# Decoder layer: another order of the start-up and of the first attention steps

**Trace summary.** One profiled execution on the slowest core, in us unless ns is written; L12 is line 12 of the kernel. 1 busy time (PEld: TensorE's weight loads), 2 busy tenths in 40 slices (PEclk: granted clock), 3 DMA queues, 4 the chain that ended last, 5 costly groups with the idle time before them and its releaser, 6 DMA issues. The chain is left out here.

```text
span 1029.0 us, 24694 instructions
## 1 busy us (share of the span) xinstructions
PE 924.6 (90%) x9038; PEld 612.5 (60%) x9038; DVE 778.5 (76%) x1511; ACT 627.3 (61%) x1598; POOL 485.7 (47%) x404
## 2 busy tenths in 40 slices
PE   0459989999999999999999599989889959999997
PEld 0447767777777777777776255555555534444443
DVE  6679989999677777867676398888988866866544
ACT  2368878878666666666666287877878723343200
POOL 1558868888622232223222244545545438964000
PEclk9989999999999999999999799999999988999999
DMA  8745554552212232313100130111011004431011
GB/s 322 244 148 167 161 191 150 165 159 85 66 40 84 97 119 75 94 42 105 43 12 32 42 123 27 43 38 38 5 41 41 17 11 125 141 92 52 1 41 42
DMA packets 46792, 90.59 MB, mean 88 GB/s; under 512 B 6048, under 2 KB 12064, under 8 KB 46688
## 3 DMA queue, kind: packets, MB, share of 16 engines
q1 hardware_dynamic: 45008, 87.76, 27.0%
q10 hardware_dynamic: 1680, 1.44, 0.4%
HBM read 84.82 MB, written 4.36 MB: 87 GB/s over the span
## 5 line engine op out<-in xcount | busy, mean ns | idle before, releaser
L462 PE MATMUL pj<-keep_xt_hi,keep_weights 128*128 128x128 f16 x2560 | 232.6, 221 | 28.6 <-PEq L68 12.0
L462 PEld LDWEIGHTS pj<-keep_xt_hi,keep_weights 128*128 128x128 f16 x2560 | 196.7, 99 | 49.2 <-issue 42.4
L462 PE MATMUL pj<-keep_xt_lo,keep_weights 128*128 128x128 f16 x1280 | 224.5, 221 | 0.0
L815 POOL TENSOR_TENSOR rot<-by_cos,by_sin 128x640 f32<-128x640 f32 x64 | 108.3, 1692 | 234.1 <-DVE by_sin L569 234.1
L532 PE MATMUL oacc<-keep_weights,c_hi 128*128 128x512 f16 x512 | 152.3, 379 | 2.2 <-DVE c_lo L678 2.2
L742 ACT ACTIVATE by_sin<-pj 64x256 f32<-64x256 f32 (+1 forms) x256 | 110.4, 431 | 40.4 <-PE pj L462 35.5
L462 PEld LDWEIGHTS pj<-keep_xt_lo,keep_weights 128*128 128x128 f16 x1280 | 126.6, 99 | 0.0
L1306 POOL TENSOR_TENSOR p_q<-p_q,q_rcp 128x512 f32<-128x512 f32 x64 | 66.7, 1043 | 99.5 <-DVE q_rcp L1141 97.7
L767 ACT ACTIVATE probs<-probs,neg_max 128x64 f32<-128x64 f32 x256 | 85.9, 336 | 27.4 <-DVE neg_max L658 22.9
L532 PE MATMUL oacc<-keep_weights,c_lo 128*128 128x512 f16 x256 | 97.0, 379 | 0.0
L854 POOL TENSOR_SCALAR keep_below<-keep_raw,keep_thr 128x512 bf16<-128x512 f32 x44 | 78.7, 1800 | 26.6 <-DVE keep_ternary L862 25.5
(11 more groups left out here) (216 smaller groups left out, 2399.9 us busy)
## 6 DMA issues: line engine op xcount, KB each, us to landing
keep_weights<-in_w_int SPq DMA_DIRECT2D x28, 640.0 KB, 5.6
keep_raw<-in_ffn_w SPq DMA_DIRECT2D x48, 256.0 KB, 2.7
keep_ffn_in<-scale_scratch SPq DMA_DIRECT2D x30, 256.0 KB, 3.5
keep_ffn_in<-in_ffn_w SPq DMA_DIRECT2D x24, 256.0 KB, 3.7
keep_wqk_lo<-scale_scratch SPq DMA_DIRECT2D x15, 256.0 KB, 4.3
keep_x_out<-scale_scratch SPq DMA_DIRECT2D x14, 256.0 KB, 3.3
keep_wqk_hi<-in_ffn_w SPq DMA_DIRECT2D x12, 256.0 KB, 3.6
keep_wqk_lo<-in_ffn_w SPq DMA_DIRECT2D x12, 256.0 KB, 4.0
```

The source lines that it names most:

```text
L462: last = nc.tensor.matmul(pj[:, out:out + HD], w[:, g, k, at:at + HD], xs[:, k * P:(k + 1) * P], start=(k == 0 and part == 0), stop=(k == ...
L815: nc.gpsimd.tensor_tensor(rot[:].rearrange("p (b h q) -> p h b q", b=2, h=GH + 1), by_cos[:].rearrange("p (h b q) -> p h b q", h=GH + 1, b=2),
```

**Old kernel.**

| | us |
|---|---|
| median of 3 runs | 1030.24 (1029.59 to 1030.91) |
| profiled execution, its time | 1030.78 |
| profiled execution, its span | 1029.0 |
| PE busy | 924.6 (90%) |
| DVE busy | 778.5 (76%) |
| ACT busy | 627.3 (61%) |
| POOL busy | 485.7 (47%) |
| first projection starts | 31.45 |

**Computes.**

```python
def _dequant_matmul(x, qw, scales):                     # 4-bit integers, one scale per 128 rows
    w = (qw.astype(jnp.float32) - 8) * jnp.repeat(scales, 128, axis=0)
    return x @ w
q, k, v = (heads(_dequant_matmul(x, qw_n, scales_n)) for n in "qkv")   # 32 query heads, 8 kv heads of 128
q, k = rope(q), rope(k)
attn = softmax(causal(q @ k.T / sqrt(128)))
x = layernorm(x + _dequant_matmul(attn @ v, qw_o, scales_o))
x = layernorm(x + linear_cross_attention(x, ctx))       # not touched
x = layernorm(x + ternary_ffn(x))                       # not touched
```

**Change tried.**

- Tiles 0 to 3 get a power of two of their own, found in `prepare_block` from half of the columns. Tiles 4 to 7 get another: DVE takes their peak in step 1, PE and DVE spread it in steps 3 and 4. `alpha` and `beta` then exist once per half.
- Group 0's projection weights are scaled and split two units at a time. The scales are spread before the columns' peak is taken, and ACT stores the scaled scales before its first high halves. An ACT instruction ahead of these takes the table load.
- Only tile 0's columns are split in `prepare_block`. Tile 1's are split at the start of `attention_block`, tiles 2 and 3's in the middle of steps 0 and 1 on DVE and ACT, before the pieces, out of the staging area instead of copies.
- Integers are awaited by unit instead of by group, and fetched two units ahead.
- Four pieces instead of six are made before step 0, six instead of seven in step 0, six instead of three in step 1; three in each later step, as before.

The diff's core (the renamed counts, `alpha[half]` and `beta[half]` left out):

```diff
 # prepare_block, SP
-            for t in range(TILES):
-                sp.dma_start(stage[:, t, :], ins["x_t"][t]).then_inc(x_in if t < TILES // 2 else x_in2, 16)
+            for t in range(TILES // 2):
+                sp.dma_start(stage[:, t, :], ins["x_t"][t]).then_inc(x_in, 16)
...
             for k in range(1, KT):
-                sp.dma_start(landing(1, k), w_int[1, k]).then_inc(keep["group_in"][1], 16)
+                sp.dma_start(landing(1, k), w_int[1, k]).then_inc(keep["unit_in"][k], 16)
+            for t in range(TILES // 2, TILES):
+                sp.dma_start(stage[:, t, :], ins["x_t"][t]).then_inc(keep["xb_in"], 16)
 # prepare_block, DVE
+            def scale(p):
+                dve.wait_ge(w_in[2 * p], 32)
+                dve.wait_ge(w_in[2 * p + 1], 32)
+                pair = slice(2 * p, 2 * p + 2)
...
-            dve.wait_ge(x_in, 64)
-            peak_of(4, stage[:, 0:4, :].rearrange("p t c -> p (t c)"))
             widest(slice(0, 4), UNITS, 1)
             powers(slice(0, 4), fac[:, 5:9], sc_factors, 1)
+            dve.wait_ge(x_in, 64)
+            chain(peak_of(4, stage[:, 0:TILES // 2, :].rearrange("p t c -> p (t c)")))
+            nc.vector.tensor_scalar(peak[:, 4:5], peak[:, 4:5], TINY, None, ALU.max).then_inc(peaked, 1)
             scale(0)
-            dve.wait_ge(x_in2, 64)
-            chain(peak_of(5, stage[:, 4:8, :].rearrange("p t c -> p (t c)")))
...
             widest(slice(4, 5), P, 2)
             powers(slice(4, 5), fac[:, 9:10], x_scaled, 2)
-            for k in range(2, KT):
-                scale(k)
-            for k in range(KT):
-                dve.wait_ge(first_hi, k + 1)
...
+            low(0)
+            scale(1)
+            dve.wait_ge(first_xt_hi, 1)
+            # xt_lo of tile 0
+            low(1)
 # prepare_block, ACT
+            act.wait_ge(ident_in, 16)
+            nc.scalar.activation(warm[:], ident[:, 0:1], ACT.Copy)
+            act.wait_ge(sc_scaled, 4)
+            act.dma_start(sc_dram, sc[:]).then_inc(keep["sc_stored"], 16)
             act.wait_ge(sc_factors, 1)
             high(0)
-            high(1)
-            for t, home in ((2, keep["c_raw"]), (3, keep["x_raw"]), (4, keep["xt32"])):
-                act.dma_start(home[:], ins["x_t"][t]).then_inc(const_in, 16)
-            act.wait_ge(sc_scaled, 4)
-            act.dma_start(sc_dram, sc[:]).then_inc(keep["sc_stored"], 16)
-            high(2)
             act.wait_ge(x_scaled, 1)
-            for t in range(2):
+            # xt_hi of tile 0
-            high(3)
+            high(1)
 # attention_block, schedule
-        return 0 if n < -1 else min(PIECES, RING if n < 0 else 2 * RING + 1 + CUTN * n)
+        return 0 if n < -1 else min(PIECES, KT if n < 0 else KT + RING if n == 0 else KT + 3 * CUTN + CUTN * n)
...
-        return t - 2 if t < ROUND else FIRST - 3 if t == ROUND else t * GROUPS - 4
+        return t - 2 if 1 < t < ROUND else -1 if t == 1 else FIRST - 3 if t == ROUND else t * GROUPS - 4
 # attention_block, SP
-                if 0 < g < GROUPS - 1 and cut == CUTN - 1:
-                    if g + 1 == GROUPS - 1:
+                ahead = unit + 2
+                if cut == 0 and 2 * KT <= ahead < GROUPS * KT:
+                    to = ahead // KT
+                    if to == GROUPS - 1:
                         sp.wait_ge(scaled, KT)
-                    sp.dma_start(... w_int[g + 1, k]).then_inc(keep["group_in"][g + 1], 16)
+                    if to == GROUPS - 2:
+                        sp.wait_ge(xt_split, ROUND - 1)
+                        sp.wait_ge(xb_peaked, 1)
+                    sp.dma_start(... w_int[to, ahead % KT]).then_inc(keep["unit_in"][ahead % KT], 16)
 # attention_block, DVE
-                dve.wait_ge(keep["group_in"][g], 16 * KT)
+                if g == 0:
+                    dve.wait_ge(keep["o_in"], 16 * KT)
+                else:
+                    dve.wait_ge(keep["unit_in"][k], 16 * g)
...
+                if n == 1:      # few_late
+                    dve.wait_ge(keep["xb_in"], 16 * ROUND)
+                    nc.vector.tensor_reduce(peak_b[:], keep["stage"][:, ROUND:, :].rearrange("p t c -> p (t c)"), AX.X,
+                                            ALU.max, apply_absolute_value=True).then_inc(wqk_chain, 1)
...
+            fold(0)
+            split_low(1)
             for j in pieces_of(-1):
                 make(j)
...
                     rope(n, 1)
+                if n in split_at and split_at[n] < ROUND:
+                    split_low(split_at[n])
                 few(n)
 # attention_block, ACT
+            split_high(1)
             early = pieces_of(-1)
-            for j in early[0:KT]:
+            for j in early[0:2]:
                 high(j)
             copy_v(0)
-            for j in early[KT:]:
+            for j in early[2:]:
                 high(j)
...
                     swap(1)
+                if n in split_at and split_at[n] < ROUND:
+                    split_high(split_at[n])
```

More of the change, by code:

```diff
@@ L72, in prepare_block @@
         w32 = whole_group(GROUPS - 3)[:, 0:KT * PC].rearrange("p (k c) -> p k c", k=KT)
-        stage = whole_group(GROUPS - 2)[:, 0:TILES * KT * P].rearrange("p (t c) -> p t c", t=TILES)
-        peak = sb("peak", [P, 6], F32)
+        stage = keep["stage"]
+        peak = sb("peak", [P, 5], F32)
+        warm = sb("warm", [P, 1], F32)
         mx = sb("mx", [4, 1], F32)
@@ L79, in prepare_block @@
         w_in = [sem(f"first_w_in{k}") for k in range(KT)]
-        sc_in, const_in, ident_in, x_in, x_in2 = (sem(s) for s in (
-            "sc_in", "const_in", "ident_in", "x_in", "x_in2"))
+        sc_in, const_in, ident_in, x_in = (sem(s) for s in ("sc_in", "const_in", "ident_in", "x_in"))
         first_scaled, first_hi, first_xt_hi = (sem(s) for s in (
@@ L100, in _ @@
             for k in range(KT):
-                sp.dma_start(landing(GROUPS - 1, k)[:, PC:WC], w_int[0, k][:, PC:WC]).then_inc(keep["group_in"][0], 16)
-            sp.dma_start(landing(1, 0), w_int[1, 0]).then_inc(keep["group_in"][1], 16)
+                sp.dma_start(landing(GROUPS - 1, k)[:, PC:WC], w_int[0, k][:, PC:WC]).then_inc(keep["o_in"], 16)
+            sp.dma_start(landing(1, 0), w_int[1, 0]).then_inc(keep["unit_in"][0], 16)
             sp.wait_ge(keep["sc_stored"], 16)
@@ L151, in peak_of, with low @@
                                                apply_absolute_value=True)
[L153 to L156, removed]
+            def scale(p):
+                dve.wait_ge(w_in[2 * p], 32)
+                dve.wait_ge(w_in[2 * p + 1], 32)
+                pair = slice(2 * p, 2 * p + 2)
+                integers = weights[:, GROUPS - 1, pair].rearrange("p k r c -> p k (r c)").bitcast(I32)
+                nc.vector.scalar_tensor_tensor(out=w32[:, pair, :], in0=integers[:, :, 0:PC], scalar=-8.0,
+                                               in1=w32[:, pair, :], op0=ALU.add, op1=ALU.mult
+                                               ).then_inc(first_scaled, 1)
+            def low(p):
+                dve.wait_ge(first_hi, p + 1)
+                pair = slice(2 * p, 2 * p + 2)
+                for part, (a, b) in enumerate(blocks[:3]):
+                    last = nc.vector.scalar_tensor_tensor(
+                        out=weights[:, 0, pair, 1, a:b], in0=w32[:, pair, a:b], scalar=fac[:, 5 + part:6 + part],
+                        in1=weights[:, 0, pair, 0, a:b], op0=ALU.mult, op1=ALU.subtract)
+                chain(last)
             nc.vector.memset(ones[:], 1.0)
@@ L164, in _ @@
             nc.vector.tensor_scalar(peak[0:UNITS, 0:4], peak[0:UNITS, 0:4], TINY, None, ALU.max).then_inc(peaked, 1)
-            dve.wait_ge(x_in, 64)
-            peak_of(4, stage[:, 0:4, :].rearrange("p t c -> p (t c)"))
             widest(slice(0, 4), UNITS, 1)
             powers(slice(0, 4), fac[:, 5:9], sc_factors, 1)
+            dve.wait_ge(x_in, 64)
+            chain(peak_of(4, stage[:, 0:TILES // 2, :].rearrange("p t c -> p (t c)")))
+            nc.vector.tensor_scalar(peak[:, 4:5], peak[:, 4:5], TINY, None, ALU.max).then_inc(peaked, 1)
             scale(0)
-            dve.wait_ge(x_in2, 64)
-            chain(peak_of(5, stage[:, 4:8, :].rearrange("p t c -> p (t c)")))
-            chain(nc.vector.tensor_tensor(peak[:, 4:5], peak[:, 4:5], peak[:, 5:6], ALU.max))
-            nc.vector.tensor_scalar(peak[:, 4:5], peak[:, 4:5], TINY, None, ALU.max).then_inc(peaked, 1)
-            scale(1)
             widest(slice(4, 5), P, 2)
             powers(slice(4, 5), fac[:, 9:10], x_scaled, 2)
-            for k in range(2, KT):
-                scale(k)
-            for k in range(KT):
-                dve.wait_ge(first_hi, k + 1)
[L181 to L185, removed]
-            for t in range(2):
-                dve.wait_ge(first_xt_hi, t + 1)
-                chain(nc.vector.scalar_tensor_tensor(out=keep["xt_lo"][:, t, :], in0=stage[:, t, :], scalar=fac[:, 9:10],
```

(148 more changed lines are left out.)

**After the run.** The edit cost 0.51% of the run time.

| | median, us | runs |
|---|---|---|
| before | 1031.33 (1028.91 to 1033.52) | 15 |
| changed | 1035.63 (1033.24 to 1041.48) | 15 |

The ratio is 1.0051, with a 95% interval of 1.0037 to 1.0064: the change made the kernel slower, by 4.3 us between the medians.

A forecast was written before the change was run, and what follows sets the result against it. Early attention was held bound by no projection running until 31.42 us, then by PE waiting for DVE. Start-up was to win 4.4 us, steps 0 to 3 net 8; 1030.2 minus 8.5 was given as 1021.5 us, range 1016 to 1027.

The forecast's parts named there:

- Start-up: Before the first projection: DVE's chain of the first group ends last, at 26.7 us, first projection at 27, 4.4 us won.
- The gaps of PE before steps 1, 2 and 3: First part of attention: the 3.5 us integer wait falls to about 2 us; PE idles some 5 and 7 before steps 2, 3.
- The sum of DVE's work: Up to rope of step 3: DVE's work sums to about 37 us, with 4 or 5 us of waiting besides.
- The step that failed: Steps 0 to 3: DVE's work plus waiting lets step 4 start near 69 us instead of 76.5; net 8 us.
- sixteen pieces are still made by the end of step 1: Weight pieces in steps 0 and 1: their total by the end of step 1 stays at sixteen.
- Afterwards the gain is kept: After the early steps: three pieces a step as before, DVE 18.96 and PE 19.87 of 20 us busy, so the gain stays.
- The rival named: Integers fetched two units ahead, not four: DVE waits half a microsecond for some 24 units, time near 1034; slower 0.04.

**Why the prediction was wrong.**

It said 1021.5 us, in 1016 to 1027, and gave faster 0.90. The kernel became slower, 1035.63 against 1031.33 us.

**The main cause.** The change spreads the early pieces as four, six and six, where they were six, seven and three. DVE then makes six pieces in step 1, while POOL by its program makes their low halves only in step 2, behind rope. A piece holds its slot of the ring of scales until its low half is made, so all six slots are held, and none comes free between rope of step 1 and rope of step 2. DVE waits 6.7 and 4.6 us there, 11.3 us in all, in a loop of POOL's low half, SP's refetch and DVE's own queue, which goes on in order. With POOL making these six low halves one step earlier, and nothing else different, the changed kernel took 1025.4 us: 10.2 us less. With nine pieces in step 0 and three in step 1 it took 1026.3. With the four, six and six put alone into the kernel before, that took 1036.8 us against 1030.7, and showed the same two waits (6.1 and 4.3 us).

The kernel before had thirteen pieces made, and their low halves too, by the end of step 0, and only three in step 1, so the slots of step 2's pieces were free early. From its timeline:

```profile
53.84 1.15 POOL L805 TENSOR_TENSOR keep_weights<-keep_x_out,keep_weights 128x512 f16<-128x512 f32 x1 [0.69 <-DVE keep_ffn_in L557]
...
55.02 0.32 SPq L414 DMA_DIRECT2D keep_x_out<-scale_scratch  x1
...
68.86 0.69 DVE L557 SCALAR_TENSOR_TENSOR keep_x_out<-keep_weights,keep_x_out 128x512 f32<-128x512 int32 x1
```

The scales of step 2's first piece were refetched at 55.02, 13.8 us ahead of their use at 68.86, and DVE did not wait. In the changed kernel they were refetched at 61.76, when DVE already stood.

**Start-up: right.** Expected was DVE's chain of the first group as what ends last, at 26.7, and the first projection at 27, instead of 31.45. It ended at 26.1 and the projection is at 26.6. The scales were stored early enough: SP went on to its ring loads at 16.0 instead of 26.0, 10 us earlier where 8 were expected.

**The gaps of PE before steps 1, 2 and 3: near for two, too long for the third.** Expected was 2 us before step 1's projection, then 5 and 7. Measured were 3.3, 6.0, and 0.6 with 2.6 us a little earlier in step 2. Step 3's projection started at 59.1 instead of 69.05, so up to there the kernel led by 10 us. The sum of DVE's work was sound: 37 us were expected up to rope of step 3, and DVE was busy 36.7 us between 26.6 and 77.0.

**The step that failed.** It was "about 37 us plus 4 or 5 us of waiting, so step 4 starts near 69". DVE's idle time in that stretch was 13.7 us and not 4 or 5 (50.4 us less the 36.7 busy), and 11.3 of it were the two waits for scales. The prediction had no term for a full ring; in the kernel before DVE waited for scales only once up to step 3, for 1.5 us. The sentence that "sixteen pieces are still made by the end of step 1" was used as evidence that nothing changes after it. Yet from step 1 on POOL makes in a step only the low halves of pieces that were made up to the step before. Of the sixteen, thirteen had their low half by the end of step 0 in the kernel before, and ten in the changed one. Both numbers follow from `made_by`, which the diff changes, and `low_by` (the count of low halves), which it leaves. Step 3's rope, which releases step 4, ended at 77.0 instead of near 69. The 11.3 us of waits is that difference and more.

The prediction's own figures for the gain did not agree either: 76.5 less 69 is 7.5 us, it goes on with 8 and subtracts 8.5, and 1030.2 less 8.5 is 1021.7 and not 1021.5. That is small beside the miss of 14 us.

**"Afterwards the gain is kept": wrong as well, by 4.9 us.** The changed kernel is 0.43 us behind at step 3 and 5.3 us at step 27. Windows of 75 to 260 us, of the kernel before:

```profile
75.00:260.00 185.00, 181.04 (x2288) 133.53 (x2287) 170.79 (x273) 150.11 (x431) 149.44 (x113) 1.00 0.51 152
```

and of the changed kernel:

```profile
75.00:260.00 185.00, 178.20 (x2237) 131.85 (x2235) 159.32 (x270) 146.87 (x419) 141.21 (x110) 0.98 0.49 155
```

PE worked 2.8 us less, in gaps such as these, from the changed kernel's timeline of PE:

```profile
94.16 0.20 PE L542 MATMUL pv<-qk_hi 128*128 128x64 f16 x1 [1.53 <-DVE qk_lo L746]
...
128.99 0.20 PE L542 MATMUL pv<-qk_hi 128*128 128x64 f16 x1 [1.29 <-DVE qk_lo L746]
```

The second row's gap stands behind a wait of DVE of 2.5 us for second scales (122.8 to 125.3). The first row's gap has another cause. In step 4 the changed kernel makes the second power of two, five small instructions of DVE from 86.40 to 89.48, behind rope and ahead of the step's pieces. The prediction had no term for them. Two of them took 1.44 and 1.19 us (rows in the last section). ACT's and DVE's halves of rope come later by this, and with them the scores. From step 4's rope to step 5's took 10.25 us, where the kernel before took 7.6. With low halves made in step 1 it was 10.1 us, also with the integer fetches moved, and in the kernel before with four, six and six alone, which has no second power of two, 7.9. So this loss of some 2.5 us comes with the second power of two and not with the ring or the integers' order. It is read from the traces; no run took that work out alone.

The granted clock adds to it. It was 0.77 in 75 to 80 us, after the gap of 9.5 us, and 0.72 in 95 to 100, where it was 1.00 before the change. Worked out from these (5 us times 0.23, and times 0.28) that is some 2.6 us of the 4.9, as an estimate. The Trainium skill, in "TensorE: Matmul & The Clock Gate", section "Part 1: The HAM clock gate", says that the array runs at 1.2 or at 2.4 GHz, and that the default is throttled and activity releases it; the trace agrees, with 0.50 granted in 70 to 75 us, behind a gap of 9.5 us, and 1.00 again in 80 to 85. What lowered the clock at 95 us is open: with the low halves made in step 1, PE had the same gap of 1.53 us, and the clock stayed at 1.00.

That also answers why the kernel with low halves made in step 1 gains 5 us and not the 8.5 that were expected of the change. It led by 6.7 us at step 3 and by 7.1 at step 4, then by 4.5 at step 5 and 4.7 at step 27: what it lost, it lost in step 4. Moving its integer fetches to where they do not stand ahead of second scales did not shorten the time (1026.8 us).

**The rival named.** The strongest way to a slower kernel was held to be integers fetched only two units ahead, for 1034 us. That the time came near it is luck: no wait of DVE for integers shows in the changed kernel's list of 0 to 160 us. The wait was for the other transfer, the scales.

**What to carry to other kernels.**

Where a ring joins three engines and a DMA, count slots held and not pieces made: a count moved between steps is safe only if the step that frees the slots moves with it. Read the free count at the start of each step, for every engine's own schedule, before adding up the busy times. And when a trace of the kernel before shows almost no wait for a buffer, that says little of one in which the same total is made in another order: here three small numbers, four, six and six, turned a gain of about 5 us (0.5%) into a loss of 4.3.

**What was not expected of the hardware.**

The same DVE instruction on a piece of 128x512, with two inputs in SBUF, took 0.69 us while POOL was idle and 2.02 us while POOL's rope sum ran. Timeline of the changed kernel, DVE and POOL:

```profile
47.61 1.98 POOL L874 TENSOR_TENSOR rot<-by_cos,by_sin 128x640 f32<-128x640 f32 x1 [0.49 <-DVE by_sin L598]
48.12 2.02 DVE L586 SCALAR_TENSOR_TENSOR keep_x_out<-keep_weights,keep_x_out 128x512 f32<-128x512 int32 x1
...
65.73 0.69 DVE L586 SCALAR_TENSOR_TENSOR keep_x_out<-keep_weights,keep_x_out 128x512 f32<-128x512 int32 x1 [6.73 <-DMA keep_x_out<-scale_scratch]
```

The Trainium skill, in "GPSIMD Engine Reference", section "Specifications", says that POOL's SBUF interfaces are shared with VectorE, with contention for DVE instructions that have two SBUF inputs; these rows agree, with the numbers given. So POOL's low halves in step 1 are not free for DVE. With them there, four DVE instructions between 51.6 and 56.4 us took 4.98 us together instead of 2.61, and rope's sum of step 2 came 2.5 us later (61.58 against 59.08). Still 10 us were won in all.

Much smaller instructions show it too. These two lines, of one element a partition, ran for the first power of two with POOL idle, and for the second in step 4:

```profile
26.69 0.15 DVE L648 SCALAR_TENSOR_TENSOR keep_fac<-keep_fac 128x1 f32<-128x1 f32 x1
26.76 0.21 DVE L650 SCALAR_TENSOR_TENSOR keep_fac<-keep_fac 128x1 f32<-128x1 f32 x1
...
86.56 1.53 POOL L874 TENSOR_TENSOR rot<-by_cos,by_sin 128x640 f32<-128x640 f32 x1 [2.54 <-DVE by_sin L598]
86.66 1.44 DVE L648 SCALAR_TENSOR_TENSOR keep_fac<-keep_fac 128x1 f32<-128x1 f32 x1
88.03 1.19 DVE L650 SCALAR_TENSOR_TENSOR keep_fac<-keep_fac 128x1 f32<-128x1 f32 x1
88.05 1.16 POOL L864 TENSOR_TENSOR keep_weights<-keep_ffn_in,keep_weights 128x512 f16<-128x512 f32 x1
```

They took 0.15 and 0.21 us, and 1.44 and 1.19 us. The slow ones ended at 88.10 and 89.22, within 0.02 us of the end of POOL's instruction beside them (88.09 and 89.21).
